# A language-model layer with eight experts: three early slots, another slot order, and W2's low parts by adding transfers

## The chip, the core and the metric

The kernel runs on one core of a Trainium2 chip. The metric is device time in microseconds (us), the median of several runs. Engines are named as in the profile: PE (TensorE matmul), PEld (its weight load), DVE (VectorE), ACT (ScalarE), POOL (GpSimd), SP (SyncE, here only a DMA queue).

## The reference, cut to what matters

```python
h = layernorm(W_word[x] + W_pos + W_seg[seg]) * gamma + beta      # 16 x 128 tokens, 256 wide
h = h + attention(layernorm(h))                                   # 16 heads of 16, window of 128
xf = layernorm(h)
scores = xf @ W_gate + b_gate                                     # 8 experts
val, idx = top_k(scores, 2)
out = h + sum over the two chosen e of val_e * (relu(xf @ W1[e] + b1[e]) @ W2[e] + b2[e])
```

The gate sees data that is fixed by the inputs. Worked out from them, the experts get 344, 24, 1923, 24, 91, 1357, 280 and 53 of the 4096 (token, expert) rows: 3, 1, 16, 1, 1, 11, 3 and 1 tiles of 128, in all 37. After six of the eight pairs of sequences expert 2 has 1444 rows and is already the largest.

## The kernel before, in words

**First half, by pairs.** The 16 sequences go in 8 pairs through embedding, attention and gate; loops over i run all engines' pieces of several pairs interleaved (PE L692 to L734, ACT L920 to L945, DVE L1213 to L1251, POOL L451 to L467). Pairs 0 to 2 get their position and segment rows from PE: `segment_rows` (L668) multiplies the identity by the position rows (K = 128 partitions) and the one-hot `seg_one_hot` by `seg_table`, both only three partitions high (K = 3). `zeros(n)` (L678) lets PE multiply a blank tile; it stands before and after the segment rows, in the last iterations and, as `zeros(12)` (L741), between the first half and the slots.

**Routing.** `route(p)` (L1168) picks two experts for each token, `before(p)` (L580) counts on PE how many earlier tokens went to each, `places(p)` (L1201) makes row numbers, and `scatter` (L435) has POOL write each token's row (its 256 values, its number, and the lower of its two experts) twice into the DRAM tensor `x_rows`, where expert e owns a stretch that starts at row e * CAP. Each stretch is padded by 128 rows without a token once the totals are known: `write_padding` (L291), four on SP's queue (L337), four on ACT's (L946).

**Tables.** With the totals DVE works out `tiles`, `ends`, the expert `slot_e`, the first row `slot_row` and the weight column `slot_col` of each of 39 slots (L1255 to L1287, `TABLE_STEPS` = 12), then `ring_wait` (three steps), which says how many sends the final reads have to wait for.

**Slots.** 39 slots (32 tiles and up to 7 more) of 128 rows, in the order of the experts; a slot past the last tile works on spare rows and sends nothing. SP loads a slot's rows (`load_slot`, L343) into one of four buffers. The first four loads wait for the table, all padding and all scatters (L352 to L357); a later one waits until the buffer's slot has been transposed and its `to_row` worked out. PE transposes (L752), multiplies by W1, transposes (L773), multiplies by W2; ACT makes the high parts (L957, L965), DVE the low parts (L1314, L1346), adds the biases (L1335, L1355) and works out `to_row` (L1338) from the lower expert in the row and `slot_e`. POOL sends the result to `y_rows` (L470), to the token's place 0 (lower expert) or 1. ACT's slot loop is a hardware loop over two slots (L974).

**Split weights.** Products are done as high times high, high times low, low times high. The full weights land in `w1_lo` and `w2_lo` (L325 to L330), ACT copies 8 pieces of 128 x 1024 into the high parts (`high_weights`, L913), and DVE subtracts (`low_weights`, L1007): W1's four pieces in i = 7 to 10 ahead of `places` (L1220), W2's four after the table (L1298). The gate values `gates` are sorted by expert after that (L1301 to L1311).

**End.** SP waits, by `ring_wait`, for all sends of the experts 0 to 6 and loads place 0 of all tokens (`first visits`, four transfers of 512 KB, L378); it waits for expert 7's sends too and loads place 1 (`second visits`, eight of 256 KB, L381). DVE does 32 multiply-adds (`mix`, L1361), ACT's queue writes h out in eight transfers (L985).

## Time and profile before

| | us |
|---|---|
| median of 3 runs (lowest, highest) | 276.19 (272.85, 278.09) |
| profiled execution, whole time | 275.0 |
| profiled execution, span | 273.1 |
| PE, DVE, ACT, POOL busy | 242.3, 211.7, 129.0, 125.8 |

The span is from the first to the last instruction of one execution; the time adds 1.9 us around it. Busy is the time in which an engine has an instruction at work; a busy engine is not always the one that everybody waits for.

### The profile page before, as it was taken

The numbers are of one execution on the slowest core, as the hardware profiler recorded it, in microseconds if no ns is written. First come the engines' busy times: TensorE is split into PE (matmuls) and PEld (weight loads), VectorE is DVE, ScalarE is ACT, GpSimd is POOL, SyncE is SP. The second block draws the span as 40 slices with busy tenths as digits, with TensorE's granted clock in tenths as the row PEclk, the third lists the DMA queues.
The fourth block names the chain that finished last, engine by engine and source line by source line (L and its number), as shares of the span: only waits on it lengthen the run. The fifth ranks groups of instructions, "written<-read, shape, count | busy, mean of one in ns | idle before, by whom it ended". The sixth has DMA issues, their size and how long they took to land.

```text
span 273.1 us, 6020 instructions
## 1 busy us (share of the span) xinstructions
PE 242.3 (89%) x1482; PEld 161.7 (59%) x1482; DVE 211.7 (78%) x719; ACT 129.0 (47%) x263; POOL 125.8 (46%) x125
## 2 busy tenths in 40 slices
PE   7989979999999999999899899599999999999000
PEld 3444425555647465465555544299998999999000
DVE  2493876989898989978738669588887888888494
ACT  1022478779696797788675200143443333333000
POOL 4355184747468761523241665015454545455300
PEclk9957999999999999999999999999999999999755
DMA  6547537465974320111110129333454535451898
GB/s 204 178 155 193 154 49 184 62 172 83 308 171 96 55 83 1 41 39 39 42 48 29 60 77 246 84 91 105 127 146 119 155 87 147 123 152 56 268 363 300
DMA packets 28505, 34.79 MB, mean 127 GB/s; under 512 B 3828, under 2 KB 25977, under 8 KB 28220
## 3 DMA queue, kind: packets, MB, share of 16 engines
q1 hardware_dynamic: 17900, 18.83, 24.8%
q0 software_dynamic: 6576, 11.84, 16.4%
q10 hardware_dynamic: 4000, 3.77, 4.2%
q8 instruction: 14, 0.23, 0.4%
q14 instruction: 15, 0.12, 0.2%
HBM read 21.92 MB, written 13.42 MB: 129 GB/s over the span
## 4 chain that ended last, share of the span: by engine, by line
PE 49%; issue 22%; POOL 13%; DVE 7%; DMA 4%; ACT 2%; SPq 1%; DVEq 0%; POOLq 0%
POOL x_rows L441 8%; PE ps L488 7%; PE ps L490 6%; PE ps L489 6%; PE ps L664 5%; PE ps L681 4%; DVE h L1362 4%; PE ps L752 4%; PE ps L773 3%; POOL rstd L414 3%; POOL h L387 3%; PE ps L542 2%; PE ps L559 2%; PE ps L544 2%; PE ps L674 2%
## 5 line engine op out<-in xcount | busy, mean ns | idle before, releaser
L470 POOL DMA_INDIRECT y_rows<-yd,to_row x39 | 38.4, 985 | 48.9 <-DVE yd L1355 27.8
L441 POOL DMA_INDIRECT x_rows<-rows,dest x32 | 31.6, 986 | 31.5 <-DVE dest L1211 23.7
L830 ACT ACTIVATE prob<-ps,rn 128x512 f32<-128x512 f32 x64 | 38.6, 687 | 7.2 <-PE ps L544 7.2
L681 PE MATMUL ps<-blank 128*128 128x512 f32 x64 | 33.8, 665 | 1.4 <-DVE blank L993 1.4
L817 ACT ACTIVATE xT_hi<-ps 128x256 fp32r<-128x256 f32 x39 | 15.0, 385 | 41.4 <-PE ps L752 23.0
L414 POOL TENSOR_TENSOR rstd<-var_e,half 128x2 f32<-128x2 f32 x16 | 12.2, 764 | 31.4 <-DVE var_e L1022 31.2
L488 PE MATMUL ps<-w_hi,xT_hi 128*128 x78 | 25.4, 326 | 0.3 <-DVE xT_lo L1314 0.3
L1314 DVE TENSOR_TENSOR xT_lo<-ps,xT_hi 128x256 fp32r<-128x256 f32 x39 | 16.6, 425 | 11.3 <-ACT xT_hi L817 10.0
L488 PE MATMUL ps<-w_hi,yT_hi 128*128 x78 | 25.1, 322 | 0.2
L965 ACT ACTIVATE yT_hi<-ps 128x256 fp32r<-128x256 f32 x39 | 15.0, 386 | 21.4 <-PE ps L773 21.4
L387 POOL DMA_INDIRECT h<-w_word,widx x16 | 21.9, 1371 | 6.6 <-issue 3.7
L664 PE MATMUL ps<-wq,xT 128*128 128x384 f32 x64 | 24.2, 525 | 0.8 <-ACT xT L817 0.8
L490 PE MATMUL ps<-w_hi,yT_lo 128*128 x78 | 22.0, 282 | 0.0
L490 PE MATMUL ps<-w_hi,xT_lo 128*128 x78 | 22.0, 281 | 0.0
L489 PE MATMUL ps<-w_lo,xT_hi 128*128 x78 | 21.9, 281 | 0.0
L489 PE MATMUL ps<-w_lo,yT_hi 128*128 x78 | 21.9, 281 | 0.0
L681 PEld LDWEIGHTS ps<-blank 128*128 128x128 f32 x64 | 12.6, 212 | 13.6 <-issue 12.0
L1017 DVE BATCH_NORM_STATS2 bn<-h 128x6 f32<-128x256 f32 x48 | 18.0, 417 | 0.4
L542 PE MATMUL ps<-qT,kT 32*128 32x512 f32 x128 | 18.2, 639 | 0.1
L752 PE MATMUL ps<-cf,qst 128*128 128x128 f32 x78 | 15.4, 279 | 3.0 <-DMA qst<-x_rows 2.4
L387 POOL DMA_INDIRECT h<-w_seg,sidx x10 | 16.3, 1627 | 3.8 <-DMA h<-w_word,widx 2.0
L664 PEld LDWEIGHTS ps<-wq,xT 128*128 128x128 f32 x64 | 12.7, 208 | 8.7 <-issue 1.8
(139 smaller groups left out, 568.5 us busy)
## 6 DMA issues: line engine op xcount, KB each, us to landing
qst<-x_rows SPq DMA_DIRECT2D x39, 129.0 KB
w_lo<-w SPq DMA_DIRECT2D x4, 1024.0 KB, 5.4
biases<-b SPq DMA_DIRECT2D x2, 1024.0 KB, 7.3
prob<-y_rows SPq DMA_DIRECT2D x4, 512.0 KB, 5.5
later<-y_rows SPq DMA_DIRECT2D x8, 256.0 KB, 6.8
out<-h ACTq DMA_DIRECT2D x8, 256.0 KB, 3.1
h<-w_pos SPq DMA_DIRECT2D x2, 512.0 KB, 3.6
x_rows<-pad_rows SPq DMA_DIRECT2D x1, 903.0 KB
```

The costliest lines, as they stand in the source:

```text
L387: nc.gpsimd.indirect_dma_start(out=h[:, t, :], out_offset=None, in_=table, in_offset=bass.IndirectOffsetOnAxis(ap=idx[:, t:t + 1], axis=0) ...
L414: nc.gpsimd.tensor_tensor(out_ap, in_ap, half[:, 0:2], ALU.pow).then_inc(done, 1)
L441: nc.gpsimd.indirect_dma_start(out=x_rows, out_offset=bass.IndirectOffsetOnAxis(ap=dest[:, t, k:k + 1], axis=0), in_=rows[:, t % (2 * RBUF ...
L470: nc.gpsimd.indirect_dma_start(out=y_rows, out_offset=bass.IndirectOffsetOnAxis(ap=to_row[:, t:t + 1], axis=0), in_=slot_y[:, n, :], in_of ...
L488: nc.tensor.matmul(out_ap, ah, bh, start=k == 0, stop=False)
L489: nc.tensor.matmul(out_ap, ah, bl, start=False, stop=False)
L490: last = nc.tensor.matmul(out_ap, al, bh, start=False, stop=k == n - 1)
L542: nc.tensor.matmul(bank(S_BANK + g), kT[r, a, :], qT[r, a, :], start=True, stop=False)
L664: last = nc.tensor.matmul(ps[:, QKV_BANK + a, 0:QKV], xT[:, k, a, :], wq[:, k, :], start=(k == 0), stop=(k == KC - 1))
L681: nc.tensor.matmul(bank(ZERO_BANK), blank[:, 0:P], blank[:], start=True, stop=True)
L752: last = nc.tensor.transpose(ps[:, SX + b, k * P:(k + 1) * P], slot_x[:, n, k * P:(k + 1) * P], ident)
L830: nc.scalar.activation(prob[:, a, g, :], bank(S_BANK + g), ACT.Exp, scale=rn[:, p % 2, c:c + 1]).then_inc(probs_ready[a], 1)
```

## The change

- **Segment rows.** `seg_table` and `seg_one_hot` are now 128 partitions high, cleared by DVE first, so both products of a segment row have K = 128. `zeros(1)` after them becomes `zeros(5)`.
- **W2.** The host lays W2 out as the kernel holds it. Its low parts no longer come from DVE: ACT writes the negated high part over the full weights, and POOL adds the weights from DRAM onto it in four adding transfers of 128 x 1024 (i = 6 to 9).
- **W1.** Its last two low parts (i = 9, 10) move behind `places`.
- **Slot order.** After six pairs the largest expert is found (`last_expert`, six instructions and a copy, and one matmul more in `before`). Its first three tiles, full by then, are slots 0 to 2; then come the other experts, and its remaining tiles last. The order of a token's two places follows, through an ACT `Square` per slot (`codes`) and a longer table (23 and 4 steps for 12).
- **Early loads.** SP loads slots 0 to 2 once the table is there and six pairs' rows are sent, behind its own four paddings; slot 3 waits as before. SP's eight reads of `ring_wait` move ahead of slot 4's load.
- **Zeros.** `zeros(12)` becomes `zeros(9)`.
- **End.** Two of the four first visits can be loaded when place 0 is complete and the last slot load is issued; the other two wait for the last slot's result. The ten gate steps run one per slot in slots 8 to 17. ACT's slot loop is written out.

```diff
@@ -37,7 +37,8 @@
 LN_STEPS, NORM_STEPS, ROPE_STEPS, STAGE_STEPS = 14, 4, 3, 3
-ROUTE_STEPS, CHOSEN_STEPS, TABLE_STEPS, RING_STEPS, SWAP_STEPS = 9, 2, 12, 3, 6
+ROUTE_STEPS, CHOSEN_STEPS, TABLE_STEPS, CODE_STEPS, RING_STEPS, SWAP_STEPS = 9, 2, 23, 4, 3, 9
+LAST_STEPS = 7
@@ -45,6 +46,8 @@
 AHEAD = 3
+COUNTED = 6
+FULL = COUNTED * 2 * P * TOPK // EXPERTS // P
@@ -262,8 +285,8 @@
         early = 2 * FIRST * P
-        seg_ids, seg_one_hot = prob_f[0:SEGS, 0:early].bitcast(I32), prob_f[0:SEGS, early:2 * early]
-        seg_table, pos_rows = y[0:SEGS, 0, :], h[:, SEQS - 1, :]
+        seg_ids, seg_one_hot = prob_f[0:SEGS, 0:early].bitcast(I32), prob_f[:, early:2 * early]
+        seg_table, pos_rows = y[:, 0, :], h[:, SEQS - 1, :]
@@ -311,7 +334,8 @@
             sp.dma_start(seg_ids, seg_rows.partition_broadcast(SEGS)).then_inc(seg_rows_in, 16)
-            sp.dma_start(seg_table, w_seg).then_inc(seg_rows_in, 16)
+            sp.wait_ge(blank_ready, 2)
+            sp.dma_start(seg_table[0:SEGS, :], w_seg).then_inc(seg_rows_in, 16)
@@ -322,12 +346,13 @@
+            for k in range(KC):
+                sp.wait_ge(words_added[5 + 2 * k], 16)
+                sp.dma_start(w1_lo[:, k, :].bitcast(F32).rearrange("p (e d) -> p e d", e=EXPERTS),
+                             w1.rearrange("e (k p) d -> k p e d", p=P)[k]).then_inc(w1_in, 16)
+            for k in range(KC):
+                sp.wait_ge(segments_added[7 + 2 * k], 16)
+                sp.dma_start(w2_lo[:, k, :].bitcast(F32), w2[k]).then_inc(w2_in, 16)
@@ -349,12 +374,19 @@
-            first_rows = [slot_at(s) for s in range(XBUF)]
+            first_rows = [slot_at(s) for s in range(FULL)]
+            for n in range(RBUF):
+                sp.wait_ge(rows_sent[n], 16 * 2 * TOPK * len(range(n, COUNTED, RBUF)))
+            for s in range(FULL):
+                load_slot(first_rows[s], s)
+            first_rows += [slot_at(s) for s in range(FULL, XBUF)]
                 sp.wait_ge(rows_sent[n], 16 * 2 * TOPK * (PAIRS // RBUF))
-            for s in range(XBUF):
+            for s in range(FULL, XBUF):
                 load_slot(first_rows[s], s)
+            sp.wait_ge(ring_steps, RING_STEPS)
+            sent = [sp.value_load(ring_wait[0:1, c:c + 1], min_val=16, max_val=16 * RINGS) for c in range(2 * YBUF)]
@@ -375,6 +404,8 @@
             for c in range(VISIT_DMAS):
+                if c == VISIT_DMAS // 2:
+                    sp.wait_ge(slot_out_ready, SLOTS)
@@ -431,6 +462,13 @@
                 power(rstd3[:], var3[:], x2_rstd_ready)
+            def low_weights(c):
+                k, a = divmod(c * PIECE, EXPERTS * D)
+                pool.wait_ge(expert_weights_high, PIECES + 2 * c + 2)
+                nc.gpsimd.dma_start(w2_lo[:, k, a:a + PIECE].bitcast(F32), w2[k][:, a:a + PIECE],
+                                    accum_op=ALU.add).then_inc(w2_low_in, 16)
@@ -465,6 +503,8 @@
                     expert_power(i - 2)
+                if 0 <= i - 2 - PIECES < PIECES:
+                    low_weights(i - 2 - PIECES)
@@ -589,8 +629,12 @@
                                  start=True, stop=False)
-                nc.tensor.matmul(o, cb[:, B_ONES:B_ONES + P], seen.rearrange("p a e -> p (a e)"),
-                                 start=False, stop=True).then_inc(before_ready, 1)
+                last = nc.tensor.matmul(o, cb[:, B_ONES:B_ONES + P], seen.rearrange("p a e -> p (a e)"),
+                                        start=False, stop=True)
+                if p == COUNTED:
+                    last = nc.tensor.matmul(ps[:, PLACE_BANK, 2 * EXPERTS:3 * EXPERTS], cb[:, B_ONES:B_ONES + P], seen[:, 0, :],
+                                            start=True, stop=True)
+                last.then_inc(before_ready, 1)
@@ -688,7 +732,7 @@
                 segment_rows(p)
-            zeros(1)
+            zeros(5)
@@ -738,7 +782,7 @@
                              start=False, stop=True).then_inc(totals_ready, 1)
-            zeros(12)
+            zeros(9)
@@ -778,7 +822,7 @@
                 if s == 0:
-                    pe.wait_ge(expert_weights_cut, 16)
+                    pe.wait_ge(w2_low_in, 16 * PIECES)
@@ -916,6 +960,10 @@
                      expert_weights_high)
+                if i >= PIECES:
+                    act.wait_ge(expert_weights_high, PIECES + 2 * c + 1)
+                    nc.scalar.activation(parts[1][:, c * PIECE:(c + 1) * PIECE], parts[0][:, c * PIECE:(c + 1) * PIECE].bitcast(F32),
+                                         ACT.Copy, scale=-1.0).then_inc(expert_weights_high, 1)
@@ -965,20 +1013,22 @@
+            def codes(s):
+                nc.scalar.activation(code[:, s:s + 1], slot_x[:, s % XBUF, D + 1:D + 2], ACT.Square,
+                                     bias=code_by[:, s:s + 1]).then_inc(code_ready, 1)
                 rows_high(s, s, reused=False)
+            act.wait_ge(code_steps, 1)
             for s in range(2):
-                rows_high(s + 2, s)
-                hidden_high(s, s, reused=False)
-            whole = SLOTS - 2 - SLOTS % 2
-            with act.Fori(2, whole, 2) as s:
-                for b in range(2):
-                    rows_high(s + b + 2, b)
-                    hidden_high(s + b, b)
-            for s in range(whole, SLOTS):
+                codes(s)
+            for s in range(SLOTS):
                     rows_high(s + 2, s % 2)
-                hidden_high(s, s % 2)
+                hidden_high(s, s % 2, reused=s >= 2)
+                if s + 2 < SLOTS:
+                    codes(s + 2)
@@ -991,8 +1041,10 @@
             V.memset(blank[:], 0.0).then_inc(blank_ready, 1)
+            V.memset(seg_table, 0.0).then_inc(blank_ready, 1)
+            V.memset(seg_one_hot, 0.0).then_inc(blank_ready, 1)
             V.memset(half[:], -0.5).then_inc(half_ready, 1)
-            V.memset(tiny[:], 1e-30).then_inc(tiny_ready, 1)
+            V.memset(tiny[:], 1e-30).then_inc(half_ready, 1)
@@ -1002,7 +1054,8 @@
             dve.wait_ge(table_in, 16)
-            V.tensor_scalar(seg_one_hot, seg_ids, cf[0:SEGS, C_ROW:C_ROW + 1], None, ALU.is_equal).then_inc(seg_picked, 1)
+            dve.wait_ge(blank_ready, 3)
+            V.tensor_scalar(seg_one_hot[0:SEGS, :], seg_ids, cf[0:SEGS, C_ROW:C_ROW + 1], None, ALU.is_equal).then_inc(seg_picked, 1)
@@ -1201,6 +1254,9 @@
                 dve.wait_ge(before_ready, p + 1)
+                if p == COUNTED:
+                    V.tensor_copy(cnt_0[:], ps[:, PLACE_BANK, 2 * EXPERTS:3 * EXPERTS]).then_inc(last_steps, 1)
+                    dve.wait_ge(last_steps, 1)
@@ -1210,6 +1266,20 @@
+            def last_expert():
+                V.max(big[:], cnt_0[:]).then_inc(last_steps, 1)
+                dve.wait_ge(last_steps, 2)
+                V.max_index(big_i[:], big[:], cnt_0[:]).then_inc(last_steps, 1)
+                dve.wait_ge(last_steps, 3)
+                V.tensor_copy(last_e[:], big_i[:, 0:1]).then_inc(last_steps, 1)
+                dve.wait_ge(last_steps, 4)
+                V.tensor_scalar(last_8[:], last_e[:], -float(EXPERTS), None, ALU.add).then_inc(last_steps, 1)
+                dve.wait_ge(last_steps, 5)
+                V.tensor_scalar(spare_0[:], last_8[:], -float(CAP), -float(FULL * P), ALU.mult, ALU.add).then_inc(last_steps, 1)
+                V.tensor_scalar(not_last[:], cf[:, C_EID:C_EID + EXPERTS], last_e[:], None,
+                                ALU.not_equal).then_inc(last_steps, 1)
@@ -1217,8 +1287,8 @@
                     normalise_outputs(i - 2)
-                if 0 <= i - 7 < PIECES:
-                    low_weights(w1_f, i - 7, i - 6)
+                if PAIRS - 1 <= i <= PAIRS:
+                    low_weights(w1_f, i - PAIRS + 1, i - PAIRS + 2)
@@ -1228,6 +1298,10 @@
                     places(i - 4)
+                if i - 4 == COUNTED:
+                    last_expert()
+                if PAIRS < i <= PAIRS + 2:
+                    low_weights(w1_f, i - PAIRS + 1, i - PAIRS + 2)
@@ -1260,34 +1334,58 @@
+            V.tensor_reduce(all_tiles[:], over[:], AX_X, ALU.add).then_inc(table_steps, 1)
...
+            dve.wait_ge(last_steps, LAST_STEPS)
+            V.tensor_tensor(tiles[:], all_tiles[:], not_last[:], ALU.mult).then_inc(table_steps, 1)
+            V.tensor_reduce(bounds[:, 1:2], all_tiles[:], AX_X, ALU.add).then_inc(table_steps, 1)
...
+            V.tensor_scalar(spare[:], slots, bounds[:, 1:2], None, ALU.is_ge).then_inc(table_steps, 1)
...
+            V.tensor_tensor(past[:], bc(tile_of, EXPERTS, 2), bc(ends[:], SLOTS, 1), ALU.is_ge).then_inc(table_steps, 1)
+            V.tensor_scalar(bounds[:, 0:1], ends[:, EXPERTS - 1:EXPERTS], float(FULL), None, ALU.add).then_inc(table_steps, 1)
...
+            V.tensor_tensor(tiles_l[:], bounds[:, 0:1], bounds[:, 1:2], ALU.subtract).then_inc(table_steps, 1)
...
+            V.scalar_tensor_tensor(slot_e[:], past[:, :, EXPERTS - 1], last_8[:], slot_e[:], ALU.mult,
+                                   ALU.add).then_inc(table_steps, 1)
...
+            V.tensor_tensor(slot_0[:], tile_of, slot_0[:], ALU.subtract).then_inc(table_steps, 1)
+            V.scalar_tensor_tensor(slot_e[:], full, last_e[:], slot_e[:], ALU.mult, ALU.add).then_inc(table_steps, 1)
+            V.tensor_tensor(slot_l[:], past[:, :, EXPERTS - 1], full, ALU.add).then_inc(table_steps, 1)
...
+            V.scalar_tensor_tensor(slot_0[:], slot_l[:], float(FULL), slot_0[:], ALU.mult, ALU.add).then_inc(table_steps, 1)
+            V.scalar_tensor_tensor(spare_by[:], tiles_l[:], float(P), spare_0[:], ALU.mult,
+            V.tensor_scalar(slot_col[:], slot_e[:], float(D), None, ALU.mult).then_inc(table_steps, 1)
...
+            V.scalar_tensor_tensor(slot_r[:], slot_0[:], float(P), slot_r[:], ALU.mult, ALU.add).then_inc(table_steps, 1)
...
+            V.scalar_tensor_tensor(slot_row[:], spare[:], spare_by[:], slot_r[:], ALU.mult,
+                                   ALU.add).then_inc(table_steps, 1)
...
+            V.tensor_scalar(code_by[:], slot_e[:], last_e[:], -0.5, ALU.add, ALU.mult).then_inc(code_steps, 1)
+            V.tensor_scalar(code_0[:], slot_e[:], last_e[:], 0.5, ALU.subtract, ALU.mult).then_inc(code_steps, 1)
+            dve.wait_ge(code_steps, 2)
+            V.tensor_tensor(code_0[:], code_0[:], code_0[:], ALU.mult).then_inc(code_steps, 1)
+            dve.wait_ge(code_steps, 3)
+            V.tensor_tensor(code_0[:], code_0[:], slot_l[:], ALU.subtract).then_inc(code_steps, 1)
+            dve.wait_ge(code_steps, CODE_STEPS)
...
+            V.tensor_tensor(ring_over[:], bc(bounds[:], RINGS * YBUF, 2),
@@ -1295,20 +1393,32 @@
+            def gates_step(n):
+                if n == 0:
+                    V.tensor_copy(turn_of[:], topi[:, :, 0:TOPK]).then_inc(swap_steps, 1)
+                elif n == 1:
+                    dve.wait_ge(swap_steps, 1)
+                    V.tensor_scalar(swap_a[:], turn_of[:], last_e[:], float(EXPERTS), ALU.is_equal, ALU.mult).then_inc(swap_steps, 1)
+                elif n == 2:
+                    dve.wait_ge(swap_steps, 2)
...
+                elif n == 9:
+                    dve.wait_ge(swap_steps, SWAP_STEPS)
+                    V.tensor_reduce(gates[:, 1, :], swap_a[:], AX_X, ALU.add).then_inc(swap_steps, 1)
@@ -1335,7 +1445,8 @@
-                    V.scalar_tensor_tensor(to_row[:, n:n + 1], slot_x[:, m % XBUF, D + 1:D + 2], slot_e[:, m:m + 1],
+                    dve.wait_ge(code_ready, m + 1)
+                    V.scalar_tensor_tensor(to_row[:, n:n + 1], code[:, m:m + 1], code_0[:, m:m + 1],
@@ -1356,6 +1467,7 @@
                     column.fetch(s + 1 + AHEAD, s + 2 + AHEAD)
+                gates_step(s - 8)
@@ -1390,6 +1502,8 @@
     cf[:, C_RING:C_RING + RINGS * YBUF] = np.arange(RINGS * YBUF)
+    cf[:, C_TILE:C_TILE + SLOTS] = np.arange(SLOTS) - FULL
+    cf[:, C_FULL:C_FULL + FULL] = 1.0
@@ -1412,7 +1526,7 @@
-        "b1": a["L0_ffn_b1"], "w2": a["L0_ffn_W2"], "b2": a["L0_ffn_b2"],
+        "b1": a["L0_ffn_b1"], "w2": a["L0_ffn_W2"].reshape(EXPERTS, KC, P, D).transpose(1, 2, 0, 3).reshape(KC, P, EXPERTS * D), "b2": a["L0_ffn_b2"],
```

## Rows read from the trace of the kernel before

**Rows 1.** Busy time by stage: us, then PE, PEld, DVE, ACT, POOL, PE clock

```profile
31.00:146.00 115.00, 111.83 (x707) 62.39 (x706) 95.81 (x350) 89.45 (x168) 62.11 (x57) 1.00 0.38 92
174.80:247.00 72.20, 70.90 (x579) 68.29 (x580) 60.07 (x181) 28.39 (x74) 32.66 (x34) 1.00 0.46 124
```

**Rows 2.** Chain of waits, first half: start us, us, what

```profile
8.41 0.62 PE ps L674 x2
...
16.32 2.00 PE ps L681 x2
18.33 0.87 PE ps L498 x4
...
19.96 4.97 PE ps L664 x8
...
33.98 2.59 PE ps L664 x8
...
53.08 1.92 PE ps L635 x8
```

**Rows 3.** Windows of 2 us in the prologue, columns as in rows 1

```profile
12.00:14.00 2.00, 2.00 (x8) 0.90 (x7) 1.74 (x6) 0.00 (x0) 1.41 (x2) 1.00 0.93 316
14.00:16.00 2.00, 2.00 (x5) 0.96 (x4) 1.93 (x7) 0.00 (x0) 1.20 (x2) 0.51 0.42 136
```

**Rows 4.** Timeline, ACT around the weight copy of i = 6

```profile
117.36 1.04 ACT L817 ACTIVATE w_hi<-w_lo 128x1024 fp32r<-128x1024 f32 x1
118.64 0.60 ACT L817 ACTIVATE xT<-ps 128x512 f32<-128x512 f32 x1 [0.24 <-PE ps L498]
120.24 1.84 ACT L830 ACTIVATE prob<-ps,rn 128x512 f32<-128x512 f32 x3 [1.00 <-PE ps L544]
```

**Rows 5.** Timeline, DVE and POOL in i = 10

```profile
156.31 1.23 DVE L1011 TENSOR_TENSOR w_lo<-w_lo,w_hi 128x1024 fp32r<-128x1024 f32 x1
...
158.55 0.96 POOL L441 DMA_INDIRECT x_rows<-rows,dest  x1 [1.62 <-DVE dest L1211]
...
159.84 0.17 DVE L1172 TENSOR_TENSOR sco<-ps,bg 128x16 f32<-128x16 f32 x1 [1.57 <-PE ps L576]
```

**Rows 6.** Chain of waits from the totals to the first slot

```profile
163.04 0.50 SPq L294
...
168.42 0.69 SPq L298
...
169.80 2.83 DMA x_rows<-pad_rows
...
172.79 1.99 DMA qst<-x_rows
...
174.82 0.45 PE ps L752 x2
```

**Rows 7.** Timeline, PE's zeros, DVE's table end and W2's low parts

```profile
162.21 10.12 PE L681 MATMUL ps<-blank 128*128 128x512 f32 x23
...
166.46 0.18 DVE L1286 TENSOR_SCALAR slot_col<-slot_e 128x39 int32<-128x39 f32 x1
...
167.71 4.63 DVE L1011 TENSOR_TENSOR w_lo<-w_lo,w_hi 128x1024 fp32r<-128x1024 f32 x4 [0.26 <-issue]
```

**Rows 8.** Waits in the slots: engine, waited for, us, times, longest

```profile
DVE xT_lo L1314 <- ACT xT_hi L817: 10.0, 30, 2.2
```

**Rows 9.** Timeline of the end: SP, the last slot on DVE, the multiply-adds

```profile
252.74 2.09 SPq L378 DMA_DIRECT2D prob<-y_rows  x4
253.28 0.43 DVE L1355 TENSOR_TENSOR yd<-ps,biases 128x256 f32<-128x256 f32 x1 [0.59 <-PE ps L490]
...
256.83 6.42 DVE L1362 SCALAR_TENSOR_TENSOR h<-prob,gates,h 128x256 f32<-128x256 f32 x16 [3.12 <-DMA prob<-y_rows]
263.17 6.42 DVE L1362 SCALAR_TENSOR_TENSOR h<-later,gates,h 128x256 f32<-128x256 f32 x16
```

**Rows 10.** A window of 2 us at the end, columns as in rows 1

```profile
256.00:258.00 2.00, 0.00 (x0) 0.00 (x0) 1.17 (x3) 0.00 (x0) 0.00 (x0) 0.60 1.03 352
```

88 lines of the change are left out of this document (49 added, 39 removed).

## The prediction

> **What bounds the kernel now.** I read the windows by stage first, to see which engine is full where. From 31 to 146 us, the interleaved pairs, PE is busy for 111.83 of 115.00 us; from 174.8 to 247, the slots, for 70.90 of 72.20; the clock is at its full level in both [rows 1]. A stage that PE fills starts when its first product can start and gets no shorter by work taken from other engines. So the change can only gain where PE is not full or not at full clock: the prologue, the step from the totals to the first slot, and the end. The chain of waits shows these three. In the prologue PE goes through segment rows, zeros, transposes and the first projection, at half pace from about 14 us on: eight pieces of the first projection take 4.97 us, eight of the next 2.59 [rows 2]. Between totals and slots the chain runs over SP's four paddings, the landing of the last, and the first slot's load; PE's first transpose is at 174.82 [rows 6]. In the end DVE runs 32 multiply-adds without a gap from 256.83 on, after it has stood idle 3.12 us for the first visits; the DMA engines move 352 GB/s then [rows 9, 10].
>
> **Prologue.** PE's 24 pieces of the segment rows (12 rows of the chain like the first of rows 2) begin at 7.98, one step of 0.43 ahead of that row; it holds two pieces in 0.62, so 0.31 each [rows 2]. The clock is 1.00 in 12 to 14 us and 0.51, the 1.2 GHz level, in 14 to 16, although PE was busy for all 2.00 us of both [rows 3]. What PE did before the clock fell was to alternate full-height products with ones three partitions high; no other product of the kernel is that low. Afterwards all are full-height. No row shows this form, so I bound it: 0.24 a piece as L635, the same 128x256 shape at full height (1.92 for eight), or 0.31 as now [rows 2]; I take 0.28, as the identity products have full height today and still share the pace of the others. Sum with the clock held: 7.98 + 24 x 0.28 = 14.7; five zeros are ten pieces at 10.12 / 23 = 0.44 [rows 7], so 19.1; transposes at full clock 0.44 (half of 0.87); copy and gap 0.76 (from 19.20 to 19.96), as before; the projection 2.59: end at 22.9, against 19.96 + 4.97 = 24.93. **Gain 2.0**, ends 1.35 and 2.9. The five zeros cost 3.5 us more than one would at that clock, and pay only by what they keep. The new memsets and SP's wait lie ahead of data that arrives at 6 us, behind PE's first zeros: nothing. From 45 us on PE is full, so I let all of the gain pass to the end.
>
> The Trainium skill ("TensorE: Matmul & The Clock Gate", Part 1) has the clock follow how busy PE has been. The rows 3 speak against that as the whole rule here, for PE had no gap and the clock fell. By that rule the height of an operand would change nothing, the clock would fall at the same place with the new rows, and the five zeros would run at half pace: that is the first rival below.
>
> **W2's low parts.** ACT gets four more copies of 128 x 1024, 1.04 us each, in i = 5 to 8. In i = 6 ACT copies the weights at 117.36 to 118.40, waits 0.24, makes xT to 119.24 and waits 1.00 for PE before the probabilities [rows 4]. 1.04 and a wait on itself of about 0.05 fit into 0.24 + 1.00 = 1.24, with 0.15 left. The other three places look alike. Cost nothing; were the cover gone, 1.1 each, 4.4 us. POOL gets four adding transfers of 512 KB. No such transfer is in the trace; the nearest rows are scatters, 0.96 us of POOL each [rows 5]. I take 1 to 2 us of POOL. The last stands ahead of the scatter at 158.55, in a gap of 1.62, on POOL's path to all eight last scatters [rows 5]. A late end of these hurts only slot 3, which PE wants two periods of 1.9 us after slot 0 (its transposes run two slots ahead): nothing up to about 3.5 us. The transfer must land by 176, for slot 0's second product; it has 18 us.
>
> **i = 10 on DVE.** Today: W1's part from 156.31 to 157.54, places, and then DVE waits 1.57 us for the gate product at 159.84 [rows 5]. Afterwards places (0.82, four dependent steps) waits for the counts at 156.8 and begins with a copy, 0.2, so it ends at 157.9; `last_expert` is five dependent steps of about 0.23, to 159.05; then the 1.22 of W1, pipelined by 0.08, to 160.2. The gate step is 0.35 us late, and all behind it. **Cost 0.35**, ends 0 and 0.8.
>
> **From the totals to slot 0.** SP's reading of four padding rows starts at 163.04 and takes 0.50; the last of four paddings is issued at 169.80 and lands at 172.63, and only then come the slot loads, first at 172.79, landed after 1.99 [rows 6]. The issue of a padding costs up to 1.4 us, so SP's queue is the path. Now slot 0 does not wait for the landing: 169.80 + 0.35 + three reads of rows 0.5 (as four at 163.04) + 0.1 = 170.75 issue, 172.75 landed, first transpose at 172.8. **Gain 2.0, the 0.35 taken off.** Ends: 2.6, if reads cost nothing and padding does not hold the load, and 0.3, if the load stands in the queue until padding has landed. I take 2.0 since issue and landing are separate rows today. The other inputs: six pairs' rows are sent by 156.93 (158.55 less the 1.62 [rows 5]), long landed. PE's nine zeros end at 162.56 + 18 x 0.44 = 170.5. DVE: the table ends today at 166.64 [rows 7]; 15 more steps (11 table, 4 code) of 0.2 each put it, with 0.35, at 170.0, ring at 170.8. It fits because 4.63 us of W2 parts [rows 7] and the gate steps after them have left; with them DVE would come at 176. What is late next is slot 3, which still waits for padding: 172.63 + 0.35 + 1.99 + 0.2 = 175.2, wanted at 172.8 + 3.8 = 176.6. Slot 4 is behind eight reads of `ring_wait` on SP, 1.0 to 3 us: issue 174.2 to 176.3, where `to_row` frees it at about 176.2. **Cost 0.2.**
>
> **Slots.** PE's work is the same: 38 slots' transposes stand in the 72.20 us of rows 1, 1.9 us each, of which PE is busy for 70.90. DVE is busy for 60.07 of 72.20 and waits for ACT's xT_hi 30 times, 10.0 us in all, 0.33 a time [rows 1, 8]. A gate step costs 0.2 in ten slots: inside that wait. ACT, busy for 28.39 of 72.20 us, gets one small Square a slot and loses its loop. **Cost 0.2**, ends 0 and 1.5.
>
> **End.** Call T the end of the last slot on DVE, today 253.71 [rows 9]. With expert 2 last, place 0 is complete after 3 + 37 - 16 = 24 slots instead of 36, so two first visits (1.05 MB) start once SP has issued the last slot load, some 10 us ahead of T, when the DMA engines are little used. Multiply-adds of eight sequences, 0.40 each, run from T to T + 3.2. The other two visits are issued at T + 0.1; the first transfer landed 4.09 us after issue today (252.74 to 256.83), with 0.5 MB ahead 3.5: a stall of 0.3 to 0.9. Take 0.6: 32 x 0.40 = 12.85 and 0.6 put DVE's end at T + 13.45. Today it is 269.59 - 253.71 = T + 15.88, and the span ends 3.5 later. DVE gives 2.4. The transfers say about the same: 2 x 0.52 + 8 x 0.26 in and 8 x 0.26 out are 5.24 MB at 352 GB/s [rows 10], 14.9 us and 2 for the latency, T + 16.9 against T + 19.4 today. **Gain 2.4**, ends 1.0 and 3.2.
>
> **Sum.** 2.0 + 2.0 + 2.4 - 0.2 - 0.2 = 6.0 us off. The profiled execution took 275.0, so 269.0; it lies 1.2 below the median of the runs, 276.19, and inside their 272.85 to 278.09.
>
> **Rivals.**
> - *The clock falls anyway.* For: PE was fully busy when it fell. Against: what it did then is what the change takes out. Then segment rows end at 16.3 as today, ten pieces of zeros at 1.00 (two in 2.00) meet the clock's return, today near 24.4: 24.5, transposes and gap 1.2, projection 2.59: 28.3, 3.4 us worse than today instead of 2.0 better, or 1.8 worse if dense zeros bring the clock back earlier. 269.0 + 3.8 to 5.4 = 274.
> - *The early loads don't get through.* They are on the same SP queue as the paddings and may be issued or land only with them (a padding's issue already takes up to 1.4 us). Gain 0.3 instead of 2.0: 270.7. Only this part would then not do what it says.
> - *The clock falls ahead of the slots.* PE's gap is 170.5 to 172.8, 2.3 us, against 172.33 to 174.82 today [rows 6, 7], without harm; after the last slot, when PE is done ahead of 253.28, the clock is down within 256 to 258, mean 0.60 [rows 9, 10]. A load 1 us later would reach that. Price: some 4 us of slots at half pace, 2 to 3 us: 272.
> - *ACT or DVE sets the slot's period; slower.* One ordered list on ACT (rows, hidden, code) and on DVE (five steps and a wait for the code) has to fit into 1.9 us. DVE has 0.33 to spare. If the code makes each period x longer, 39 x is lost: from x = 0.16 on the 6.0 us are gone; at x = 0.25, 9.8 us, the time is 278.8. For it: DVE is at 83% and each code is a link between two engines. Against: a code is wanted a slot later than it is made, and ACT is idle for half the period.
>
> **How the numbers follow.** Forecast 0.50; clock in the prologue 0.18; loads 0.12; clock at the slots 0.08; period 0.07; others 0.05. The range: the forecast's own bounds add up to about 265 to 272.5; the first rival's 274 is mostly taken in, the period's not. 265.0 to 274.0. About 2%, 5.5 us, is what a measurement of this kernel tells from no change. From 276.19 faster by 2% is under 270.7: most of the forecast (0.44), half of the loads' case (0.06), some of the others (0.05): 0.55. Slower by 2% is only a large x: 0.04. Within: 0.41.
>
> **What would show it.** Right: clock 1.00 from 12 to 24 us and a first projection of 2.6 us ending near 23; POOL's adding transfers over before 176 with slot 0's second product not waiting for them; slot 0's load issued right behind the last padding, first transpose about 4 us earlier than now (2 + 2); 1.9 us a slot; DVE's multiply-adds beginning at once after the last slot. Wrong: long zeros in the prologue; slot loads that land with or after the padding; ACT or DVE without idle time in a slot; a stall of over 1 us in the multiply-adds.

## The result, and the profile after

The kernel after takes 270.95 us in the median of 15 runs (269.52 to 272.8), the kernel before 276.19 (272.85 to 278.09), also of 15; the ratio of the two is 0.9893, 95% interval 0.9858 to 0.9929. The runs of the kernel before lie in two heaps, and the ratio compares runs within 1.5% of the fastest of each kernel, so it is nearer to one than the ratio of the medians. The change makes the kernel 1.1% faster, half of the forecast's 2.2%; 269.0 us was forecast, and 270.95 lies in its range. The profiled execution took 271.82 us (span 269.9), against 275.0 (span 273.1): 3.2 us less, where 6.0 were forecast. All sums below are made between these two executions.

First the windows of the kernel after, which answer to rows 1, 3 and 10 (us, then PE, PEld, DVE, ACT, POOL, PE clock, DMA share, GB/s).

```profile
12.00:14.00 2.00, 2.00 (x7) 1.05 (x6) 1.74 (x5) 0.00 (x0) 1.81 (x2) 1.00 0.92 313
14.00:16.00 2.00, 2.00 (x6) 0.95 (x5) 1.76 (x8) 0.00 (x0) 1.03 (x3) 1.00 0.85 301
16.00:24.00 8.00, 6.87 (x21) 3.03 (x19) 6.24 (x21) 3.12 (x7) 5.14 (x5) 1.00 0.61 181
...
171.00:174.00 3.00, 2.19 (x11) 2.14 (x11) 1.10 (x4) 0.87 (x5) 0.00 (x0) 0.63 0.17 44
174.00:177.00 3.00, 3.00 (x22) 2.87 (x22) 2.23 (x8) 1.53 (x6) 0.00 (x0) 0.81 0.01 3
177.00:180.00 3.00, 1.90 (x17) 1.69 (x16) 1.54 (x6) 0.61 (x3) 1.00 (x1) 1.00 0.34 93
...
248.00:252.00 4.00, 2.20 (x15) 1.60 (x13) 2.81 (x8) 0.39 (x1) 2.34 (x3) 1.00 0.12 38
```

The clock now stays at 1.00 in 14 to 16 us, where it was 0.51 [rows 3]. In place of that a new fall stands at the start of the slots: 0.63, then 0.81, and in 177 to 180 PE is busy for 1.90 of 3.00 us only. The DMA engines move 38 GB/s in 248 to 252 us, the last three microseconds ahead of the multiply-adds and the first of them.

Next the chain of waits in the prologue of the kernel after, which answers to rows 2 (start us, us, what).

```profile
7.75 0.43 PE ps L718 x2
...
12.50 4.29 PE ps L725 x10
...
17.15 0.67 PE ps L538 x4
...
18.58 2.83 PE ps L708 x8
...
21.44 0.71 ACT sq L913
```

Two pieces of the segment rows take 0.43 instead of 0.62 [rows 2], so 0.215 each; ten pieces of zeros take 4.29; the first projection takes 2.83 instead of 4.97 [rows 2]. It ends at 21.4 instead of 24.93.

Then the timeline around the totals and the first slots of the kernel after (start, us, engine, line, operation; in brackets the idle time before it and what ended it), which answers to rows 5 to 7, with two rows of POOL's adding transfers and of ACT.

```profile
114.11 1.05 ACT L861 ACTIVATE w_hi<-w_lo 128x1024 fp32r<-128x1024 f32 x1
115.19 1.06 ACT L965 ACTIVATE w_lo<-w_hi 128x1024 fp32r<-128x1024 f32 x1
...
116.98 1.26 ACT L874 ACTIVATE prob<-ps,rn 128x512 f32<-128x512 f32 x2 [0.24 <-PE ps L584]
...
153.74 0.98 POOL L470 DMA_DIRECT2D w_lo<-w  x1
...
159.51 0.16 DVE L1329 COPY cnt<-ps 128x8 f32<-128x8 f32 x1
...
160.61 2.92 SPq L321 DMA_DIRECT2D x_rows<-pad_rows  x4
...
164.46 0.26 DVE L1375 SCALAR_TENSOR_TENSOR slot_row<-spare,spare_by,slot_r 128x39 int32<-128x39 f32 x1
...
170.31 0.75 PE L796 MATMUL ps<-cf,qst 128*128 128x128 f32 x4 [3.26 <-DMA qst<-x_rows]
...
178.59 0.44 PE L796 MATMUL ps<-cf,qst 128*128 128x128 f32 x2 [1.10 <-DMA qst<-x_rows]
```

The four paddings cost SP 2.92 us; it then waits for the table of rows (164.72), reads three of them, and issues the first slot's load at 167.24. That lands after 3.0 us, PE having stood still for 3.26. What follows on SP is in the chain of waits of the kernel after, followed back from slot 4's load.

```profile
164.20 5.86 DMA x_rows<-rows,dest
...
170.28 0.33 SPq L369
...
170.66 0.28 SPq L389
...
174.98 0.27 SPq L389
...
175.69 0.28 SPq L366
...
176.56 1.99 DMA qst<-x_rows
```

The last scatter lands at 170.06 and frees slot 3's load. Then SP reads `ring_wait` eight times, from 170.66 to 175.5, and only after that can issue slot 4's load, which PE waits for.

Last the end of the kernel after, which answers to rows 8 and 9: a row of the waits in 175 to 253 us (engine, waited for, us, times, longest), then the timeline.

```profile
DVE xT_lo L1424 <- ACT xT_hi L861: 1.7, 2, 1.4
```

```profile
241.38 10.56 SPq L409 DMA_DIRECT2D prob<-y_rows  x4
...
250.25 0.76 DVE L1466 TENSOR_TENSOR yd<-ps,biases 128x256 f32<-128x256 f32 x2 [1.09 <-DMA y_rows<-yd,to_row]
250.92 3.25 DVE L1474 SCALAR_TENSOR_TENSOR h<-prob,gates,h 128x256 f32<-128x256 f32 x8
254.53 3.30 DVE L1474 SCALAR_TENSOR_TENSOR h<-prob,gates,h 128x256 f32<-128x256 f32 x8 [0.36 <-DMA prob<-y_rows]
259.11 6.47 DVE L1474 SCALAR_TENSOR_TENSOR h<-later,gates,h 128x256 f32<-128x256 f32 x16 [1.27 <-DMA later<-y_rows]
...
252.11 4.62 SPq L412 DMA_DIRECT2D later<-y_rows  x8
```

The multiply-adds begin right behind the last slot (T = 251.01), without the 3.12 us of rows 9, but the last slots wait 1.09 us for a send, and the multiply-adds 0.36 and 1.27 for visits.

**Where the 3.2 us went.** In each row the time between two marks, before and after, with the forecast beside it.

| from, to | before | after | moved | forecast |
|---|---|---|---|---|
| start, end of the first projection | 24.93 | 21.4 | -3.5 | -2.0 |
| on to the totals' copy | 137.7 | 138.1 | +0.4 | +0.35 |
| on to slot 0's transposes | 12.17 | 10.80 | -1.4 | -2.35 |
| on to slot 4's transposes | 5.90 | 8.28 | +2.4 | +0.2 |
| on to T | 72.99 | 72.42 | -0.6 | +0.2 |
| on to the end of the span | 19.4 | 18.9 | -0.5 | -2.4 |
| sum | | | -3.2 | -6.0 |

Before, slot 4's transposes stand at 180.72 and T at 253.71. The loss against the forecast is 2.2 us at the start of the slots, 1.9 at the end and 1.0 ahead of slot 0; 1.5 more from the prologue and 0.8 more from the slots hide part of it. These are two executions; the table at the head of the experiments shows which of the rows come back in others. The loss at the start of the slots does, most of the loss at the end does not.

### The profile page after: what moved, and what is told of

Its sections match the earlier page's. It is cut to its first block, busy times and chain, and to the rows that moved or that the text cites. A ratio compares the mean times of both kernels' runs of the same rounds, so it can differ in the third digit from the quotient of the medians.

```text
span 269.9 us, 5977 instructions
## 1 busy us (share of the span) xinstructions
PE 236.6 (88%) x1485; PEld 162.2 (60%) x1485; DVE 215.5 (80%) x743; ACT 139.9 (52%) x306; POOL 131.1 (49%) x129
## 4 chain that ended last, share of the span: by engine, by line
PE 55%; issue 14%; POOL 10%; DMA 9%; DVE 5%; SPq 2%; ACT 2%; DVEq 0%; POOLq 0%
PE ps L708 8%; PE ps L582 6%; POOL y_rows L510 5%; PE ps L584 5%; PE ps L599 5%; PE ps L679 4%; POOL x_rows L479 4%; PE ps L528 3%; PE ps L538 3%; PE ps L529 3%; PE ps L530 3%; PE ps L551 3%; DMA later<-y_rows 3%; PE ps L650 2%; DMA y_rows<-yd,to_row 2%
## 5 line engine op out<-in xcount | busy, mean ns | idle before, releaser
L479 POOL DMA_INDIRECT x_rows<-rows,dest x32 | 32.6, 1018 | 26.8 <-DVE dest L1267 18.7
L725 PE MATMUL ps<-blank 128*128 128x512 f32 x66 | 32.2, 624 | 1.4 <-DVE blank L1043 1.4
L528 PE MATMUL ps<-w_hi,xT_hi 128*128 x78 | 26.2, 336 | 0.8 <-DVE xT_lo L1424 0.8
L708 PE MATMUL ps<-wq,xT 128*128 128x384 f32 x64 | 22.1, 489 | 0.8 <-ACT xT L861 0.8
L529 PE MATMUL ps<-w_lo,xT_hi 128*128 x78 | 22.5, 289 | 0.0
L725 PEld LDWEIGHTS ps<-blank 128*128 128x128 f32 x66 | 12.4, 200 | 12.7 <-issue 10.9
L1445 DVE TENSOR_TENSOR y<-ps,biases 128x256 f32<-128x256 f32 x39 | 16.6, 425 | 3.5 <-PE ps L530 2.4
```

Of the source, the lines that this page charges most:

```text
L479: nc.gpsimd.indirect_dma_start(out=x_rows, out_offset=bass.IndirectOffsetOnAxis(ap=dest[:, t, k:k + 1], axis=0), in_=rows[:, t % (2 * RBUF ...
L528: nc.tensor.matmul(out_ap, ah, bh, start=k == 0, stop=False)
L529: nc.tensor.matmul(out_ap, ah, bl, start=False, stop=False)
L708: last = nc.tensor.matmul(ps[:, QKV_BANK + a, 0:QKV], xT[:, k, a, :], wq[:, k, :], start=(k == 0), stop=(k == KC - 1))
L725: nc.tensor.matmul(bank(ZERO_BANK), blank[:, 0:P], blank[:], start=True, stop=True)
L1445: V.tensor_tensor(hid[:, m % 2, :], ps[:, 2 + m % 2, 0:D], b1_f[:, bass.ds(column(m), D)], ALU.add).then_inc(hidden_ready, 1)
```

## The experiments

Each kernel was timed against the kernel before. Edits are on the kernel after unless said otherwise. This table has one profiled execution of each: the time from one mark to the next (totals' copy, first transposes of slot 0, first transposes of slot 4, T, end of the span), PE's idle time just ahead of slot 0, and the lowest clock of the windows 171 to 174, 174 to 177 and 177 to 180 us. All in us, the clock as a share.

| kernel | totals to slot 0 | slot 0 to slot 4 | slot 4 to T | T to end | idle | clock |
|---|---|---|---|---|---|---|
| before | 12.2 | 5.9 | 73.0 | 19.4 | 2.07 | 1.00 |
| before, new prologue | 12.3 | 7.0 | 71.9 | 19.8 | 2.18 | 0.50 |
| after | 10.8 | 8.3 | 72.4 | 18.9 | 3.26 | 0.63 |
| low rows, one zero | 10.9 | 8.2 | 72.5 | 18.1 | 3.40 | 0.50 |
| full rows, one zero | 11.1 | 8.0 | 73.1 | 17.7 | 3.53 | 0.50 |
| low rows, five zeros | 11.0 | 8.3 | 73.1 | 17.6 | 3.42 | 0.50 |
| W2 on DVE | 11.2 | 8.4 | 73.6 | 17.5 | 3.69 | 0.70 |
| loads not early | 12.2 | 8.5 | 72.5 | 17.6 | 4.64 | 0.50 |
| `zeros(12)` | 11.2 | 8.3 | 72.1 | 17.4 | 1.06 | 1.00 |
| reads late | 11.2 | 7.7 | 73.2 | 17.9 | 3.70 | 0.50 |
| both | 10.8 | 5.9 | 73.5 | 18.4 | 0.67 | 1.00 |
| no early visits | 11.0 | 8.2 | 72.4 | 20.7 | 3.49 | 0.50 |
| visits spread | 10.9 | 7.0 | 73.3 | 15.9 | 0.75 | 0.61 |

The marks up to slot 4 agree within some 0.5 us where the edit does not touch them, except where the clock fell in one execution and not in the other: from slot 0 to slot 4 that makes 7.0 instead of 5.9, both in the kernel before with its new prologue and in the last kernel of the table beside the one with both edits. From slot 4 to T they spread from 71.9 to 73.6, so the table above can't show the 0.6 that the slots seem to give. From T to the end the profiled execution of the kernel after is the longest of the seven that have its end and its place of the reads: 18.9, against 17.4 to 18.1.

**The prologue: height and zeros apart.** First the second product three partitions high again, with one zero.

```diff
-  last = nc.tensor.matmul(o, seg_one_hot[:, t * P:(t + 1) * P], seg_table, start=False, stop=True)
+  last = nc.tensor.matmul(o, seg_one_hot[0:SEGS, t * P:(t + 1) * P], seg_table[0:SEGS, :], start=False, stop=True)
...
-            zeros(5)
+            zeros(1)
```

> The changed kernel with the prologue as before: the second product of a segment row three partitions high again, one zero after them. Theory 1, the height of the products holds the clock: it falls near 14 us again, the first projection takes about 4.9 us and its squares start near 25 instead of 21.4; the time comes out 3 to 3.5 us above the changed kernel, ratio to the kernel before 1.000. Rival, the clock at this place is a matter of the moment PE starts and not of the rows: within 1 us of the changed kernel, ratio 0.989 to 0.993.

274.86 us (271.01 to 276.06), ratio 0.9947, 0.9895 to 0.9998: by the median 3.9 above after, as the theory has it and a little more; the ratio lies between the theory's 1.000 and the rival's 0.989 to 0.993, and its interval just overlaps that of after. Its windows:

```profile
12.00:14.00 2.00, 2.00 (x7) 1.00 (x8) 1.74 (x7) 0.00 (x0) 0.98 (x2) 1.00 0.51 178
14.00:16.00 2.00, 2.00 (x4) 0.40 (x3) 1.93 (x8) 0.00 (x0) 1.20 (x2) 0.74 0.75 248
```

The clock falls again while PE is fully busy, and the projection ends at 25.3. It does not happen in every execution: three of the twelve runs took 271.0 to 271.8, as after. Then full height kept and only the zeros cut, `zeros(5)` to `zeros(1)`.

> The changed kernel with one zero instead of five behind the full-height segment rows. Theory 1a, the height alone keeps the clock: 1.00 through 14 to 24, the transposes wait for ACT instead of zeros (16.6 instead of 17.15), same time, ratio 0.989. Theory 1b, the clock needs the zeros too: PE idle from about 13 to 16.6 drops it, first projection 4.9 us, time 2 to 3 us more, ratio 0.998.

273.41 us (272.57 to 274.45), ratio 0.9975, 0.9941 to 1.0008. Its windows in the prologue:

```profile
12.00:14.00 2.00, 1.61 (x6) 0.70 (x4) 1.74 (x5) 0.00 (x0) 1.80 (x2) 1.00 1.02 333
14.00:16.00 2.00, 0.00 (x0) 0.00 (x0) 1.76 (x8) 0.27 (x1) 1.04 (x2) 1.00 1.05 352
16.00:18.00 2.00, 1.11 (x4) 0.71 (x4) 1.75 (x8) 0.82 (x2) 1.56 (x2) 0.57 0.28 89
```

Full-height products alone get through their 24 pieces at full clock, and then PE has nothing to do until the rows are normalised; after that gap the clock is 0.57 in 16 to 18 and 0.50 in the four microseconds behind it, and the projection takes 4.98 us again. So the height keeps the clock while the segment rows run, and the zeros keep it behind them. All twelve runs lie above 272.5, so the zeros' share is clear: the intervals of this kernel and of after don't meet. Third, the reverse: low products, and five zeros.

> The kernel after with the second product of the segment rows three partitions high again, and its five zeros kept; together with the runs of narrow rows with one zero and of full-height rows with one zero this sets height and zeros apart. Theory (both are needed: low products let the clock fall at 14 us, PE's idle time ahead of the transposes lets it fall at 16): the clock is at 0.5 to 0.7 in 14 to 16 us, the five zeros run at half pace in part, 4.3 us and up to 2 more, and bring it back before or in the projection; the projection ends between 22.5 and 25.5, and the time is 1 to 3.5 us above the kernel after, ratio 0.993 to 1.0. Rival (the five zeros alone are enough, height gives nothing): clock 1.00 throughout, projection ends near 21.5 to 22, ratio 0.989.

273.93 us (272.27 to 278.15), ratio 0.9958, 0.99 to 1.0016. Its profiled execution is the longest of the six, 278.15, so only the order of things in the prologue is read from it, in the chain of waits:

```profile
11.98 0.62 PE ps L718 x2
12.60 1.15 PE ps L717 x2
...
17.20 7.29 PE ps L725 x10
```

The clock falls among the low products (a pair from 0.62 to 1.15, at 12.6 us, some 1.4 earlier than expected), and the ten pieces of zeros take 7.29 us instead of 4.29. The projection ends at 28.5; the prediction's first rival, dense zeros behind a clock that has fallen, puts it at 28.3. By the medians neither part alone brings the 271 of both, though the interval of this kernel and that of after overlap. The moment at which PE starts is not what decides: the segment rows begin at 6.95 to 7.82 us in the three profiles with low products (before, and the first and third edit), which all lose the clock among them, and at 7.07 to 8.02 in the ten with full height, which all keep it there. Fourth, the prologue alone, put into the kernel before.

```diff
-        seg_ids, seg_one_hot = prob_f[0:SEGS, 0:early].bitcast(I32), prob_f[0:SEGS, early:2 * early]
-        seg_table, pos_rows = y[0:SEGS, 0, :], h[:, SEQS - 1, :]
+        seg_ids, seg_one_hot = prob_f[0:SEGS, 0:early].bitcast(I32), prob_f[:, early:2 * early]
+        seg_table, pos_rows = y[:, 0, :], h[:, SEQS - 1, :]
...
-            zeros(1)
+            zeros(5)
```

> The kernel before with the change's prologue alone: the second product of the segment rows at full height, with zeros under it, and five zeros instead of one. Theory (the prologue is most of what the change gave): the clock stays at 1.00 from 12 to 30 us, the first projection takes 2.8 us and ends near 21.4 instead of 24.93, 3.5 us less, all of it seen at the end: ratio 0.987, about 272 us, and the runs lie closer together than those of the kernel before. Rival (the change gave its gain by the other parts; the prologue's gain is lost on the way, as something else bounds the pairs): ratio 0.995 to 1.0.

272.8 us (271.9 to 273.64), ratio 0.9923, 0.9877 to 0.9969, beside 275.78 (272.32 to 278.13) of the kernel before in the same comparison. 3.0 us by the medians, where 3.5 were expected, and the spread of 5.8 us (11 runs) shrinks to 1.7 (6 runs). The prologue is more than half of what the whole change gives, and carries through the pairs undiminished: the totals' copy comes at 159.13 instead of 162.65. What the rest of the change adds is 1.9 us by the medians (272.8, 270.95), and the intervals of the two overlap. The clock falls at the start of its slots, though nothing was changed there and PE's gap is 2.18 us beside 2.07 in the kernel before, which kept its clock:

```profile
171.42 0.44 PE L753 MATMUL ps<-cf,qst 128*128 128x128 f32 x2 [2.18 <-DMA qst<-x_rows]
```

```profile
174.00:177.00 3.00, 3.00 (x16) 3.00 (x15) 1.86 (x6) 1.10 (x3) 0.00 (x0) 0.50 0.16 50
```

**W2's low parts.** The four copies of ACT and the four adding transfers are taken out, and DVE subtracts the parts after the table, as before.

```diff
-                if 0 <= i - 2 - PIECES < PIECES:
-                    low_weights(i - 2 - PIECES)
...
-                    pe.wait_ge(w2_low_in, 16 * PIECES)
+                    pe.wait_ge(expert_weights_cut, 16)
...
+            for c in range(PIECES):
+                low_weights(w2_f, c, PIECES + c + 1)
```

> The changed kernel with W2's low parts back on DVE, behind ring_wait; ACT's negated copies and POOL's adding transfers left out. Forecast's view: the parts, 4.63 us, end near 172 instead of DVE being ready at 167.3; the first xT_lo is then 0.7 us later than 171.20: ratio 0.991 to 0.993. Rival, nothing, or a gain, since the adding transfer in front of the last scatters is gone (their last landed 5.9 us after its issue) and slot 3 comes earlier: ratio 0.989 or less.

271.4 us (270.25 to 272.48), ratio 0.9906, 0.9872 to 0.994: the same as after. DVE does the four parts from 167.46 to 172.09 there, just in time: its first low part of slot 0 follows at once, 1.02 us behind the first transposes instead of 0.89. The adding transfers bring nothing that is measured, and cost nothing.

**The start of the slots.** The first three loads wait for all rows and paddings, as slot 3's does.

```diff
+            sp.wait_ge(padding_written, 16 * (EXPERTS + 1))
             for n in range(RBUF):
-                sp.wait_ge(rows_sent[n], 16 * 2 * TOPK * len(range(n, COUNTED, RBUF)))
+                sp.wait_ge(rows_sent[n], 16 * 2 * TOPK * (PAIRS // RBUF))
```

> SP waits for the landing of all paddings and of the last rows ahead of the first three slots' loads, as it does ahead of slot 3's in the kernel after (issued there at 170.28, against 167.24 of slot 0's). The order of the slots, the visits and the prologue stay as in the kernel after. Theory (the early loads came as the change says): slot 0's load is issued some 3 us later, near 170.3, PE's first transpose comes near 173.3 instead of 170.31, and slot 3 and slot 4 wait for nothing that slot 0 has not waited for, so the stall of 1.1 us ahead of slot 4 is mostly gone; the time is 3.0 - 1.1 = 1.9 us above the kernel after, 272.9, and a further 0.5 if the longer gap keeps the clock down for longer: ratio to the kernel before 0.995 to 0.999. Rival (the early loads bring nothing to the end, as slot 3's load and the eight reads set the pace of the slots anyway): the same time as the kernel after, 271, ratio 0.989.

272.45 us (271.2 to 273.3), ratio 0.9907, 0.9862 to 0.9952: 1.5 us above after by the medians, though the intervals overlap widely. Its chain and its timeline:

```profile
164.45 5.12 DMA x_rows<-rows,dest
...
169.80 0.36 SPq L369
```

```profile
171.94 1.32 PE L797 MATMUL ps<-cf,qst 128*128 128x128 f32 x4 [4.64 <-DMA qst<-x_rows]
```

The load goes out 2.56 us later than in the kernel after (169.80, 167.24) and PE starts only 1.63 later: with the scatters landed, a load takes 2.1 us, among them 3.0. In the other profiles with early loads PE starts 2.4 to 3.2 us behind the issue. So the early loads do come early, and here lose one of their 2.6 us while the scatters are still under way. The stall ahead of slot 4 did not go, as the theory had it: it is 0.92, since the eight reads stand there as before. Next the clock: three more zeros ahead of the slots, `zeros(9)` to `zeros(12)`.

> The changed kernel with twelve zeros instead of nine between totals and slots. Theory 2: PE's gap of 3.3 us ahead of slot 0 lets the clock fall (0.81 in the window 171 to 180), which costs some 1.7 us; with three more zeros the gap is 0.6 us, the clock stays at 1.00, up of slot 0 goes at 0.12 us a piece; time 1.0 to 1.7 us less than the changed kernel, ratio 0.983 to 0.986, or less of it, since slot 4's load then arrives late by more. Rival, slot 4's load sets the pace anyway: the clock holds but PE's stall at slot 4 grows from 1.1 to near 2.8 us and the time stays, ratio 0.989.

271.8 us (270.36 to 273.52), ratio 0.9905, 0.987 to 0.994: no gain. The windows and one row of the timeline say why.

```profile
171.00:174.00 3.00, 2.32 (x17) 1.89 (x16) 1.47 (x5) 1.52 (x5) 0.00 (x0) 1.00 0.18 51
174.00:177.00 3.00, 2.52 (x21) 2.21 (x19) 2.89 (x9) 1.41 (x5) 0.00 (x0) 1.00 0.02 5
177.00:180.00 3.00, 1.06 (x9) 1.06 (x10) 0.27 (x2) 0.38 (x1) 1.00 (x1) 1.00 0.43 132
```

```profile
178.94 0.44 PE L796 MATMUL ps<-cf,qst 128*128 128x128 f32 x2 [2.43 <-DMA qst<-x_rows]
```

The clock is full, PE is through with the first slots sooner, and waits 2.43 us for slot 4's load instead of 1.10. The load is issued at 176.47, as in the kernel after (176.56), for the reads stand ahead of it. Then the eight reads alone are moved behind the last slot load.

```diff
-            sp.wait_ge(ring_steps, RING_STEPS)
-            sent = [sp.value_load(ring_wait[0:1, c:c + 1], min_val=16, max_val=16 * RINGS) for c in range(2 * YBUF)]
...
+            sp.wait_ge(ring_steps, RING_STEPS)
+            sent = [sp.value_load(ring_wait[0:1, c:c + 1], min_val=16, max_val=16 * RINGS) for c in range(2 * YBUF)]
```

> The changed kernel with SP's eight reads of ring_wait behind all slot loads, as before the change. Theory 3: the reads take 5 us of SP ahead of slot 4's load, PE waits 1.1 us for it; without them slot 4 is issued near 174.5 and PE does not wait: time 1.0 us less than the changed kernel, ratio 0.985. Cost on the other side: the first visits are issued 3 to 4 us later, which may help or hurt the end. Rival, slot 4 is held by to_row of slot 0 anyway: no change at slot 4, ratio 0.989.

270.74 us (270.11 to 271.87), ratio 0.984, 0.9787 to 0.9893. In its profile slot 4 waits for nothing, and the clock is 0.50 in 171 to 177. Both edits together:

> Both edits at once: twelve zeros ahead of the slots and the eight reads behind all slot loads. Theory 5, the half clock and the late load of slot 4 stand in each other's shadow (with nine zeros the slow first slots use up most of the reads' delay; with twelve the saved time turns into waiting for slot 4), so only both together pay: clock 1.00 and no stall at slot 4, time 2 to 3 us less than the changed kernel, ratio 0.980. Rival, slot 4 is held by to_row of slot 0 or by the landing: a stall near 178 stays, ratio 0.984 or more.

269.66 us (269.2 to 270.59), ratio 0.9853, 0.9816 to 0.9889. Its windows:

```profile
171.00:174.00 3.00, 2.32 (x17) 1.87 (x16) 1.45 (x5) 1.52 (x5) 0.00 (x0) 1.00 0.25 72
174.00:177.00 3.00, 3.00 (x25) 2.66 (x24) 2.92 (x9) 1.44 (x6) 0.00 (x0) 1.00 0.20 57
177.00:180.00 3.00, 2.44 (x21) 2.23 (x21) 1.91 (x6) 1.23 (x4) 1.00 (x1) 1.00 0.50 133
```

1.3 us below after by the medians, and both faults are gone from the trace. From slot 0 to slot 4 the profiles say how the two hang together: 8.3 us in after, 8.3 with the zeros, 7.7 with the reads late, 5.9 with both, which is the 5.9 of the kernel before. So each hides most of the other there. The slots behind give 1.1 of the 2.4 back (73.5 instead of 72.4), 0.56 of it as a wait ahead of slot 5. The times of whole executions don't show as much: the intervals of after and of all three edits overlap, and the lowest ratio of the three is that of the reads alone, 0.984.

**The end.** All four first visits wait for the last slot.

```diff
-                if c == VISIT_DMAS // 2:
+                if c == 0:
                     sp.wait_ge(slot_out_ready, SLOTS)
```

> The changed kernel with all four first visits waiting for the last slot's result, none early. Theory 4: two early visits of 512 KB slow a send to 6.0 us of landing, and DVE waits 1.1 us for its buffer near the end; without them that stall goes, but the end is set by the transfers, 1 MB more of them after the last slot, 2.9 us at 360 GB/s: time 1.5 to 2 us more than the changed kernel, ratio 0.995. Rival, as forecast, the early visits give 2.4 us: ratio 0.998. Second rival, they give nothing: ratio 0.989 or less.

274.4 us (274.0 to 275.35), ratio 0.999, 0.9954 to 1.0027: 3.4 us above after by the medians, 2.3 between the spans of the profiled executions. Its timeline:

```profile
251.11 0.43 DVE L1466 TENSOR_TENSOR yd<-ps,biases 128x256 f32<-128x256 f32 x1 [0.58 <-issue]
255.31 3.25 DVE L1474 SCALAR_TENSOR_TENSOR h<-prob,gates,h 128x256 f32<-128x256 f32 x8 [3.77 <-DMA prob<-y_rows]
```

From T (251.54) to the end of its span (272.2) are 20.7 us, against 18.9 after and 17.4 to 18.1 in the six other profiles with that end: two early visits are worth 1.8 to 3.2. But before it was 19.4, and 19.8 with the new prologue, for there the first visits are issued at 252.74, a microsecond ahead of T [rows 9]. Against the kernel before, the end is 0.5 us shorter in the profile of after, and 1.3 to 2.4 in the six others.

Last, with `zeros(12)` too, the first visits in eight pieces of 256 KB, one behind each of the last eight slot loads, and the reads of `ring_wait` one behind each of the loads of slots 16 to 23. (Place 0 is complete after slot 24 for these inputs; the kernel waits for it at slot 31.)

```diff
+            def first_visit(c):
+                sp.dma_start(visits[0][:, 2 * c:2 * c + 2, :], back[0][:, 2 * c:2 * c + 2, :]).then_inc(first_visits_in[c // 2], 16)
...
             for s in range(whole, SLOTS):
                 next_slot(s, s % XBUF)
+                if s < whole + 2 * YBUF:
+                    c = s - whole
+                    sent.append(sp.value_load(ring_wait[0:1, c:c + 1], min_val=16, max_val=16 * RINGS))
+                if s == SLOTS - PAIRS:
+                    wait_for_slots(0)
+                if s >= SLOTS - PAIRS:
+                    first_visit(s - SLOTS + PAIRS)
```

> As the kernel with both edits, and the first visits in eight pieces of 256 KB, one behind each of the last eight slot loads (place 0 is complete after slot 24 for these inputs; the reads of ring_wait one by one behind slots 16 to 23). Theory 6, the end is set by the bytes that are left after the last slot: with all 2.1 MB of place 0 moved ahead, 4.2 MB are left, so the end is 2.9 us shorter than with two early visits if they don't slow the sends: last slot to end 16 us instead of 18.9, ratio 0.970. Rival, the transfers beside the slots slow loads and sends so that PE stalls by as much as is gained: ratio 0.98 or more, PE idle inside 225 to 248.

268.35 us (266.53 to 269.52), ratio 0.9792, 0.9731 to 0.9852: just below the interval of the kernel after, and the fastest of all. Its timeline:

```profile
250.57 0.42 DVE L1471 TENSOR_TENSOR yd<-ps,biases 128x256 f32<-128x256 f32 x1 [0.53 <-issue]
250.91 6.43 DVE L1479 SCALAR_TENSOR_TENSOR h<-prob,gates,h 128x256 f32<-128x256 f32 x16
257.27 6.41 DVE L1479 SCALAR_TENSOR_TENSOR h<-later,gates,h 128x256 f32<-128x256 f32 x16
```

No send is late, the multiply-adds run for 12.8 us without a stall, and T to the end is 15.9 us (250.99 to 266.9), 2.5 less than with both edits at the start of the slots (18.4) and 1.5 less than the shortest of the others. The reads have no part in that stretch, so this much is the visits'. In this profile the clock is at 0.82 and 0.61 in 171 to 177 all the same, with a gap of only 0.75 us ahead of the slots; what decides there is open.

## Why the prediction was right and wrong

- **Prologue: right mechanism, term too small.** 2.0 forecast, 3.5 measured, beyond the upper end of 2.9. The 24 pieces took 5.42 us (7.08 to 12.50) instead of 6.72, for they go at 0.215 instead of 0.28, and they began 0.9 us sooner; a gap of 0.35 behind the zeros, transposes of 0.67 instead of 0.44 and a projection of 2.83 instead of 2.59 give 0.8 back. The nearest row, 0.24, was dismissed for 0.28 because the identity products had full height all along; but the low product slowed its neighbour too. The first rival (the clock falls anyway) fell: the rows show it at 1.00 throughout. The Trainium skill ("TensorE: Matmul & The Clock Gate", Part 1), by which the clock follows how busy PE has been, holds for the zeros, where an idle PE let the clock fall (0.57 behind the empty window of the run with one zero); that a fully busy PE loses it among low products is what the rows show beside it.
- **W2's low parts: right.** Nothing, in both directions. ACT's second copy stands in the time that it waited before (1.06 at 115.19, then 0.24 of waiting instead of 1.00 [rows 4]); POOL's issue was 0.98, at the lower end of 1 to 2 us.
- **i = 10: right as far as it can be seen.** 0.35 forecast, +0.4 from the first projection to the totals, and +0.5 to +0.75 in the other profiles with the new first half. The row holds all that changed between the two marks, so it does not show the steps of i = 10 by themselves.
- **Totals to slot 0: the landing was mis-sized.** With the prologue's 3.5 taken off, the load was forecast to be issued at 170.75 - 3.5 = 167.25 and was at 167.24, if partly for another reason: the paddings needed 2.92 us of SP instead of 6.08, and SP waited for DVE's table. It was forecast to land in 2.0 us, "since issue and landing are separate rows today", and took 3.0. The row of 1.99 was taken behind the last scatter; the eight scatters that the early load now runs among were not priced. From the totals to slot 0 the change gives 0.9 to 1.4 us in all profiles with early loads, where 2.35 was forecast.
- **Eight reads of `ring_wait`: the step that failed most.** Forecast 1.0 to 3 us of SP and 0.2 on the path; measured 4.9 us and a stall of 1.10, which becomes 2.43 once the clock is held. The row of 0.50 for four padding rows [rows 6] is one load instruction that fetches all four; the eight values of `ring_wait` are read by one load each, 0.54 to 0.60 us from start to start, and 0.43 us more pass once among them for a reason that the profile does not show. The price was on record in the trace of the kernel before, where the same eight reads stand behind the last slot load (ns least/median/most, first and last start in us):

```profile
L367 SPq TENSOR_LOAD <-ring_wait x8: 203/266/611, 243.8 to 248.2; - x8
```

  The Trainium skill ("DMA: Bandwidth & Descriptors", Latency and other measured facts) gives a floor of about 600 ns for a `tensor_load`; by it the eight would be an estimated 4.8 us, and the trace agrees for the eight, with 4.9. For one load it does not: its own row is 0.26 to 0.28 us, and there the measurement decides. The place, SP's queue ahead of slot 4, was named in the prediction; only the price was not.
- **The clock ahead of the slots: a rival that came true beside the forecast.** It was given 0.08 and the condition "a load 1 us later": the load was 1.0 us later, the gap 3.26 instead of 2.3, and the clock fell to 0.63 and 0.81. In the forecast's sum it had no share. With the reads it makes the 2.4 us of the table, for with both mended they are gone (5.9 from slot 0 to slot 4). That the length of the gap is the cause is not shown: with gaps of 3.26 us and more the clock fell in all eight profiles, but with shorter ones it fell in two of five (at 2.18 and 0.75, not at 2.07, 1.06 and 0.67).
- **End: right mechanism, less than forecast, how much less is open.** 2.4 forecast; 0.5 in the two profiles compared, under the lower end of 1.0, but 1.3 to 2.4 with the six other profiles that have the same end. The start of the multiply-adds at T and the two early visits were right. The profile of after has three things that the forecast lacks. The send behind the two visits of 512 KB, issued at 244.03, took 6.0 us to land and held `yd` for 1.09 (in T, so partly in the row above). The DMA engines then stand nearly idle, as the other two visits wait for the last slot. Behind them the second visits' first piece lands 7.0 us after issue, where DVE waits 1.27. The stalls in the multiply-adds are 1.6 us instead of the 0.6 assumed, and DVE's end is T + 14.6 instead of T + 13.45; from there to the end of the span are 4.3 us instead of 3.5. The 1.27 stands in this execution alone: in the six others DVE never waits for the second visits. A send is late in three of the seven (1.09, 0.89, 0.47).
- **Slots: right.** The period did not grow; DVE waits 1.7 us for ACT instead of 10.0 [rows 8]. Slot 4 to T is 0.6 shorter instead of 0.2 longer, but by the table at the head of the experiments that is within what executions differ by. The slower rival (ACT or DVE sets the period) fell.
- **The range.** Added straight, the ends that the prediction gives for its terms reach from 266 to 274.5, not from 265 to 272.5; the range as stated hardly differs from that.

So the step that failed is the way from the totals to slot 4: it was to become 2.2 us shorter and became 1.0 longer, 3.2 us lost, more than the 2.8 by which the forecast as a whole came out too good. In the two profiles compared the end loses 1.9 more, and the prologue and the slots give 2.3 more than was forecast; that the time still lies in the range is partly luck. `zeros(12)`, the spread reads and the spread visits together reach 268.35, about where the forecast put the change (269.0), with the same 1.5 in it.

## What to carry to other kernels

Zeros that keep PE at full clock paid in the prologue, and brought no time ahead of the slots while a late load stood behind them: look for the next limit before adding them. Work out the gap that they bridge with the landing time under load, not with that of a quiet queue. Count every register read on a queue that feeds PE at its own price, taken from a row with the same instruction, and read it where it hides. Loads that can be started before the last result shorten the end: half of place 0 early gave 1.8 to 3.2 us against none, all of it early 1.5 to 2.5 more. Whether the smaller pieces of the last run have a part in that was not tested. And look at more than one profiled execution before a microsecond at the end is explained.

## What the runs showed of the hardware

- PE was busy for 2.00 of 2.00 us with products of which every second pair was three partitions high, and the clock fell from 1.00 to 0.51 [rows 3]; with the same products at full height it stayed at 1.00 while they ran, in ten profiles of ten. The low product was also no cheaper: 0.31 a piece against 0.215 at full height, for the same 128 x 256 result, at a granted clock of 1.00 both times.
- A register read from a tile costs SP 0.54 to 0.60 us, start to start, of which the load is 0.27; eight took 4.9.
- From the issue of a slot load of 129 KB to PE's first transposes it took 2.0 and 2.1 us behind the scatters for slot 0 (before, loads not early), 2.0 and 2.5 for slot 4 (after, `zeros(12)`), and 2.4 to 3.2 for slot 0 among the scatters. The last scatter landed in 5.86 us with the early loads and in 5.12 without them, so most of its length is there without the loads.
- The runs of the kernel before spread over 5.8 us; with the clock held in the prologue and nothing else changed, over 1.7. The two other kernels with low products spread over 5.1 and 5.9, those with full height over 1.4 to 3.3.
